# Self attention's rotation, softmax and filler work rearranged in a two-layer perceiver kernel

## What was changed

Seven things. The rotation reads queries and keys from PSUM, without ScalarE's copy. The exponential's result goes unnormalised into the product with the values; a second product of the same probabilities with a mask gives the sums, and VectorE divides behind both. The fills round the exponential are regrouped (b3k is gone, b5 gets a key chunk, m4 a value unit), and ScalarE does middle parts later in the b stages. GpSimd's two clears for the feed-forward stage wait for the rotation in place of the normalised rows. Four loads go behind the context rows on the sync queue. Clock-keeping matmuls read the zeros tile. Nine more of them stand between the first score blocks of the second cross attention.

```diff
-"b3": "vvv", "b3k": "vvkk", "b4": "h", "b5": "t", ... "m4": ""
+"b3": "vvkvv", "b4": "h", "b5": "tk", ... "m4": "v"
@@ sync
+            sp.dma_start(WE[:, 2 * D:], weight[:, 2 * D:]).then_inc(ready("weight_in"), 16)
+            sp.dma_start(RO[:, :], row).then_inc(ready("row_in"), 16)
+            sp.dma_start(CO[:, :], const).then_inc(ready("const_in"), 16)
+            sp.dma_start(BC[:, :], bconst).then_inc(ready("bconst_in"), 16)
             sp.dma_start(F12[:, 0, :], f1).then_inc(ready("f1_in"), 16)
@@ gpsimd
             next(powers)
-            gp.wait_ge(ready("xn"), 2)
+            gp.wait_ge(ready("rope0"), 1)
             gp.memset(c_in, 0.0).then_inc(ready("c_zeros"), 1)
             gp.memset(c_pg, 0.0).then_inc(ready("c_zeros"), 1)
@@ tensor
-                    pe.matmul(PS[:, bank, :], zeros[:, :], BC[:, 0:512], start=True, stop=True)
+                    pe.matmul(PS[:, bank, :], zeros[:, :], zeros[:, :].unsqueeze(1).to_broadcast([128, 4, 128]), start=True, stop=True)
...
-            pe.wait_ge(ready("bconst_in"), 16)
             keep_clock(8, 7)
...
             fill("b3")
-            fill("b3k")
-            pe.wait_ge(ready("pb"), 1)
+            pe.wait_ge(ready("eb"), 1)
...
-                mm = pe.matmul(PS[32 * c:32 * c + 32, 0, 0:128], b_v2[:, c * 32:c * 32 + 32], b_pt[:, c * 128:c * 128 + 128],
-                               start=True, stop=True)
+                for n, of_key in enumerate((b_v2, co("vmask"))):
+                    mm = pe.matmul(PS[32 * c:32 * c + 32, 3 * n, 0:128], of_key[:, c * 32:c * 32 + 32], b_pt[:, c * 128:c * 128 + 128],
+                                   start=True, stop=True)
...
                 if n % 2 == 0 and n < 12:
                     fill(f"m{n // 2}")
+                if n >= 4:
+                    keep_clock(1, 7)
@@ scalar
-            ac.dma_start(BC[:, :], bconst).then_inc(ready("bconst_in"), 16)
...
-                        middle_parts(sum(x in SPLIT_OF for x in range(SLOT_UNITS[slot][0])))
+                        behind = 2 if slot[0] == "b" else 0
+                        middle_parts(sum(x in SPLIT_OF for x in range(SLOT_UNITS[slot][0])) - behind)
...
-            ac.wait_ge(ready(f"ctxT_in{len(PIECES) - 1}"), 16)
-            ac.dma_start(WE[:, 2 * D:], weight[:, 2 * D:]).then_inc(ready("weight_in"), 16)
-            ac.dma_start(CO[:, :], const).then_inc(ready("const_in"), 16)
-            ac.dma_start(RO[:, :], row).then_inc(ready("row_in"), 16)
...
-            ac.wait_ge(ready("qkv_ps"), 1)
-            ac.activation(b_qk[0:T, :], PS[0:T, 0, 0:2 * D], ACT.Copy).then_inc(ready("qkv"), 1)
@@ vector
-            ve.wait_ge(ready("qkv"), 1)
+            ve.wait_ge(ready("qkv_ps"), 1)
+            qk_ps = PS[0:T, 0, 0:2 * D]
...
-            ve.wait_ge(ready("eb"), 1)
-            ve.tensor_reduce(b_sum, s3, X, ALU.add).then_inc(chain, one())
-            ve.tensor_scalar(b_sum, b_sum, 1e-8, None, ALU.add).then_inc(chain, one())
-            ve.reciprocal(b_rc, b_sum).then_inc(chain, one())
-            ve.tensor_tensor(out=s3, in0=s3, in1=bcast(b_rc, T, inner=True), op=ALU.mult).then_inc(ready("pb"), 1)
-            fill("b3k")
+            fill("b3")
             ve.wait_ge(ready("ob_ps"), 1)
...
+            half = [PS[:, 0:4:3, a * T:a * T + T] for a in range(2)]
+            ve.tensor_scalar(b_ot.rearrange("p (n t) -> p n t", n=2), half[1], co("amask")[:, 1:2], None, ALU.mult)
+            ve.scalar_tensor_tensor(out=on, in0=half[0], scalar=co("amask")[:, 0:1], in1=b_ot..., op0=ALU.mult, op1=ALU.add)
+            ve.tensor_scalar(b_ot[:, 0:T], b_on[:, T:2 * T], 1e-8, None, ALU.add)
+            ve.reciprocal(b_ot[:, T:2 * T], b_ot[:, 0:T])
+            ve.tensor_tensor(out=b_oT, in0=b_on[:, 0:T], in1=b_ot[:, T:2 * T], op=ALU.mult).then_inc(ready("oTb"), 1)
```

More of the change, by code:

```diff
@@ L63 @@
 ROW_PIECES = [(24, 33), (0, 8), (33, 41), (8, 16), (41, NT), (16, 24)]
-SLOTS = {"s0": "k", "s1": "k", "s2": "k", "a1": "h", "a2": "t", "a3": "kk", "b0": "v", "b1": "vvkk", "b2": "k", "b3": "vvv", "b3k": "vvkk", "b4": "h",
-         "b5": "t", "b6": "kbv", "c0": "v", "c1": "b", "c2": "v", "c3": "v", "c4": "v", "c5": "bbv", "c6": "v", "c7": "vvv",
-         "d0": "v", "d1": "v", "m0": "vv", "m1": "v", "m2": "v", "m3": "v", "m4": "", "m5": ""}
+SLOTS = {"s0": "k", "s1": "k", "s2": "k", "a1": "h", "a2": "t", "a3": "kk", "b0": "v", "b1": "vvkk", "b2": "k", "b3": "vvkvv", "b4": "h",
+         "b5": "tk", "b6": "kbv", "c0": "v", "c1": "b", "c2": "v", "c3": "v", "c4": "v", "c5": "bbv", "c6": "v", "c7": "vvv",
+         "d0": "v", "d1": "v", "m0": "vv", "m1": "v", "m2": "v", "m3": "v", "m4": "v", "m5": ""}
 UNITS, SLOT_UNITS, SLOT_STEPS = [], {}, {}
@@ L197, in cut @@
             return of[:, at[0] - n:at[0]]
-        b_qk, b_t1, b_t2, b_r = cut(256), cut(256), cut(256), cut(256)
-        b_kblk, b_s, b_pt, b_qrT, b_v2, b_oT, b_ot = cut(1024), cut(512), cut(512), cut(64), cut(128), cut(64), cut(64)
-        b_mx, b_sum, b_rc = cut(8), cut(8), cut(8)
+        b_t1, b_t2, b_r = cut(256), cut(256), cut(256)
+        b_kblk, b_s, b_pt, b_qrT, b_v2, b_oT, b_ot, b_on = cut(1024), cut(512), cut(512), cut(64), cut(128), cut(64), cut(128), cut(128)
+        b_mx = cut(8)
         c_lg, c_permT = scratch[:, 6016:6080], scratch[:, 6080:6144]
@@ L395, in fill @@
                     if kind == "b":
+                        pe.wait_ge(ready("bconst_in"), 16)
                         by_query = PS[:, bank, :].rearrange("p (h q) -> p q h", h=H)
@@ L418, in _ @@
             pe.wait_ge(ready("pool_set"), 2)
-            for _ in range(14):
-                pe.matmul(PS[:, 0, :], zeros[:, :], zeros[:, :].unsqueeze(1).to_broadcast([128, 4, 128]), start=True, stop=True)
+            keep_clock(14, 0)
             transpose_xn(pe, 0)
@@ L1085, in _ @@
             ve.wait_ge(ready("const_in"), 16)
-            ve.wait_ge(ready("qkv"), 1)
-            qk, t2 = (a.rearrange("p (h c two) -> p two h c", two=2, c=HD // 2) for a in (b_qk[0:T, :], b_t2[0:T, :]))
-            ve.tensor_tensor(out=b_t1[0:T, :].rearrange("p (h c) -> p h c", c=HD), in0=b_qk[0:T, :].rearrange("p (h c) -> p h c", c=HD),
+            ve.wait_ge(ready("qkv_ps"), 1)
+            qk_ps = PS[0:T, 0, 0:2 * D]
+            qk, t2 = (a.rearrange("p (h c two) -> p two h c", two=2, c=HD // 2) for a in (qk_ps, b_t2[0:T, :]))
+            ve.tensor_tensor(out=b_t1[0:T, :].rearrange("p (h c) -> p h c", c=HD), in0=qk_ps.rearrange("p (h c) -> p h c", c=HD),
                              in1=bcast(co("cos0", T), 2 * H), op=ALU.mult).then_inc(chain, one())
@@ L1113, in _ @@
             fill("b2")
-            ve.wait_ge(ready("eb"), 1)
-            ve.tensor_reduce(b_sum, s3, X, ALU.add).then_inc(chain, one())
+            fill("b3")
+            ve.wait_ge(ready("ob_ps"), 1)
+            on = b_on.rearrange("p (n t) -> p n t", n=2)
+            half = [PS[:, 0:4:3, a * T:a * T + T] for a in range(2)]
+            ve.tensor_scalar(b_ot.rearrange("p (n t) -> p n t", n=2), half[1], co("amask")[:, 1:2], None, ALU.mult).then_inc(chain, one())
             settle()
-            ve.tensor_scalar(b_sum, b_sum, 1e-8, None, ALU.add).then_inc(chain, one())
+            ve.scalar_tensor_tensor(out=on, in0=half[0], scalar=co("amask")[:, 0:1], in1=b_ot.rearrange("p (n t) -> p n t", n=2),
+                                    op0=ALU.mult, op1=ALU.add).then_inc(chain, one())
             settle()
-            ve.reciprocal(b_rc, b_sum).then_inc(chain, one())
+            ve.tensor_scalar(b_ot[:, 0:T], b_on[:, T:2 * T], 1e-8, None, ALU.add).then_inc(chain, one())
             settle()
-            ve.tensor_tensor(out=s3, in0=s3, in1=bcast(b_rc, T, inner=True), op=ALU.mult).then_inc(ready("pb"), 1)
-            fill("b3k")
-            ve.wait_ge(ready("ob_ps"), 1)
-            ve.tensor_scalar(b_ot, PS[:, 0, T:2 * T], co("amask")[:, 1:2], None, ALU.mult).then_inc(chain, one())
+            ve.reciprocal(b_ot[:, T:2 * T], b_ot[:, 0:T]).then_inc(chain, one())
             settle()
-            ve.scalar_tensor_tensor(out=b_oT, in0=PS[:, 0, 0:T], scalar=co("amask")[:, 0:1], in1=b_ot, op0=ALU.mult, op1=ALU.add)\
-                .then_inc(ready("oTb"), 1)
+            ve.tensor_tensor(out=b_oT, in0=b_on[:, 0:T], in1=b_ot[:, T:2 * T], op=ALU.mult).then_inc(ready("oTb"), 1)
             fill("b4")
```

## What the kernel has to compute

```python
x = x + L0_xattn(layernorm(x), ctx)          # one head, 6272 keys
x = x + L0_attn(layernorm(x))                # 16 heads of 8, rotary, causal
x = x + L0_ffn(layernorm(x))                 # tokens sent to 128 experts
x = x + L1_xattn(layernorm(x), ctx)          # 16 heads, 6272 keys, relative bias
x = x + L1_attn(layernorm(x))
x = x + L1_ffn(layernorm(x))                 # 64 experts, top 8

# L0_attn, the part the change rewrites
q, k = _rope(q, cos, sin), _rope(k, cos, sin)
scores = where(causal, einsum(q, k) * scale, min)
ex = exp(scores - max(scores))
attn = ex / (sum(ex) + 1e-08)
o = einsum(attn, v); out = o @ w_out.T + b_out
```

## Where the time went without the edit

| | before |
|---|---|
| median time | 215.39 us |
| the profiled execution: its time, its span | 214.59 us, 212.5 us |
| mean granted TensorE clock | 0.974 |
| PE, DVE, ACT, POOL busy | 191.7, 139.6, 98.2, 24.3 us |
| granted clock in the slice from 90.3 to 95.6 us | 0.5 |
| TensorE's wait for the last context rows (L476, 27.36 us) | 0.26 us |
| sum, add, reciprocal and multiply of the softmax (L1115 to L1121) | 50.56 to 52.42 us |

### Its profile

How to read it: one execution, slowest core, us unless ns; L and a number is a source line. 1 busy time by engine, 2 the same in 40 slices (tenths; PEclk the granted TensorE clock), 3 DMA queues, 4 the chain that set the end, 5 groups by cost and what they waited for, 6 DMA issues and landing times.

```text
span 212.5 us, 5403 instructions
## 1 busy us (share of the span) xinstructions
PE 191.7 (90%) x2232; PEld 122.1 (57%) x2232; DVE 139.6 (66%) x370; ACT 98.2 (46%) x205; POOL 24.3 (11%) x32
## 2 busy tenths in 40 slices
PE   7999979777769979799999999999999998888994
PEld 2435754425454956357686767676767873344373
DVE  2485445795582656989898989898985124754831
ACT  2246204637734544027575756666667560200840
POOL 3060002642462320000000000000000001001000
PEclk9999999999996999859999999999999999999999
DMA  6999996144753743767599968970000000000000
GB/s 228 403 330 340 345 432 241 31 166 174 170 185 131 163 166 123 223 181 200 163 354 253 219 153 258 393 319 3 3 2 3 3 3 0 0 0 3 0 0 6
DMA packets 15215, 33.83 MB, mean 159 GB/s; under 512 B 1992, under 2 KB 8456, under 8 KB 14409
## 3 DMA queue, kind: packets, MB, share of 16 engines
q1 hardware_dynamic: 14614, 32.23, 48.3%
q10 hardware_dynamic: 578, 1.27, 1.7%
HBM read 28.64 MB, written 4.85 MB: 158 GB/s over the span
## 4 chain that ended last, share of the span: by engine, by line
PE 45%; DVE 26%; issue 11%; SPq 7%; DMA 5%; ACT 4%; POOL 1%; POOLq 0%; DVEq 0%; ACTq 0%
DVE mx L1223 10%; PE PS L679 9%; PE PS L667 9%; PE PS L640 7%; SPq L252 6%; DMA ctxN<-ctx_n_dram 5%; PE PS L413 2%; PE PS L806 2%; DVE bias_tiles L994 2%; PE PS L408 1%; PE PS L570 1%; SPq L250 1%; PE PS L670 1%; PE PS L695 1%; ACT k_parts L846 1%
## 5 line engine op out<-in xcount | busy, mean ns | idle before, releaser
L923 ACT ACTIVATE f<-PS 128x512 f32<-128x512 f32 (+1 forms) x104 | 53.2, 573 | 35.5 <-PE PS L667 34.9
L1223 DVE TENSOR_REDUCE mx<-PS 128x1 f32<-128x512 f32 (+1 forms) x104 | 62.6, 651 | 7.1 <-PE PS L640 6.0
L679 PE MATMUL PS<-f,v_ones 128*17 128x128 f32 x784 | 27.5, 274 | 0.1
L679 PEld LDWEIGHTS PS<-f,v_ones 128*17 128x17 f32 x784 | 20.2, 97 | 4.6 <-issue 3.2
L667 PE MATMUL PS<-q_stacked,ctxN 99*128 99x128 bf16 x196 | 21.0, 225 | 1.0 <-DVE q_stacked L1203 0.8
L640 PE MATMUL PS<-ctxN,q_stacked 96*128 96x512 bf16 (+1 forms) x52 | 19.9, 406 | 1.5 <-DVE mx L1223 1.2
L667 PE MATMUL PS<-q_stacked,k_parts 99*128 99x128 bf16 x196 | 20.1, 219 | 0.8 <-DVE q_stacked L1203 0.5
L322 POOL TENSOR_TENSOR rstd<-vareps,first_sb 64x1 f32<-64x1 f32 x6 | 3.3, 545 | 142.7 <-DVE vareps L362 141.3
L667 PEld LDWEIGHTS PS<-q_stacked,ctxN 99*128 99x128 bf16 x196 | 14.2, 100 | 8.1 <-issue 3.6
L640 PE MATMUL PS<-k_parts,q_stacked 96*128 96x512 bf16 (+1 forms) x52 | 18.8, 369 | 0.0
L413 PE MATMUL PS<-weight_sb,ctxT 128*128 128x128 f32 x98 | 15.6, 292 | 3.1 <-DVE bias_tiles L994 2.8
(11 more groups left out here) (263 smaller groups left out, 276.6 us busy)
## 6 DMA issues: line engine op xcount, KB each, us to landing
f<-f_dram SPq DMA_DIRECT2D x2, 2048.0 KB, 12.8
ctxT<-ctx_t_dram SPq DMA_DIRECT2D x5, 512.0 KB, 7.2
ctxN<-ctx_n_dram SPq DMA_DIRECT2D x5, 512.0 KB, 10.2
ctxT<-up_dram SPq DMA_DIRECT2D x2, 1024.0 KB, 7.1
scratch<-down_dram SPq DMA_DIRECT2D x2, 1024.0 KB, 9.3
k_rows<-k_parts SPq DMA_DIRECT2D x3, 640.0 KB
k_parts<-k_rows SPq DMA_DIRECT2D x12, 144.0 KB
k_rows<-k_parts SPq DMA_DIRECT2D x3, 512.0 KB
```

Source lines behind the costliest of these rows:

```text
L679: mm = pe.matmul(PS[32 * i:32 * i + 17, 6 + hp % 2, 0:128], VX[:, 4 * g + i, hp, :], Pr[:, k % PROB_SLOTS, i * 128:i * 128 + 128], start=( ...
L923: ac.activation(Pr[:, k % PROB_SLOTS, 0:w], PS[:, MAX_BANKS + k % ST_BANKS, 0:w], ACT.Exp).then_inc(ready("probs"), 1)
L1223: ve.tensor_reduce(mx1[:, b, n:n + 1], PS[:, k % MAX_BANKS, 0:w], X, ALU.max).then_inc(ready("part_max"), 1)
```

## Expected

The prediction took the key rows' save and read-back chain, without slack, as the bound: 215.4 + 3.0 us for the late first save = 218.4. It predicted 218.2 us, range 215.8 to 220.2.

## Timing with the edit

Slower: a run takes 0.71% more time than it did.

| | before | after |
|---|---|---|
| median of 20 runs each, taken together | 216.48 us | 217.74 us |
| ratio after to before, 95% interval | | 1.0071 (1.0040 to 1.0101) |
| the profiled execution: time, span | 214.59, 212.5 us | 217.50, 215.4 us |
| mean granted TensorE clock in it | 0.974 | 0.958 |

What follows compares the result with a forecast made beforehand.

Steps and rivals of the forecast that it cites:

- The gain in self attention: Self attention: quicker rotation, shorter softmax and 0.3 us wait for context rows let scores start about 2 us earlier.
- the first save issues 3.0 us later, every later save and read-back with it: Key rows' transfers: GpSimd's clears wait for the rotation, delaying saves; tenth score block starts near 89.5 instead of 86.5.
- TensorE's bare wait: Second cross attention: TensorE idles about 5 us ahead of the tenth score block.
- the chain of transfers wholly without slack: Key rows' trip through device memory: save, wait, read back, three times on one queue, has no slack.
- The clock in the score blocks: Second cross attention: dummies end before the wait, clock falls as before (0.5 in the slice from 90.3 us), dummies win nothing.
- Because the transfers themselves run quicker: Key-row transfers: quicker runs from a later start swallow the save's delay, giving 211.5 us; faster by over 1% got 0.12.

## Looking back

### Why the prediction was right, and where it was not

**The main cause is the late first save.** GpSimd's two clears were made to wait for the rotation, and the key subtractions stand behind them. The first save of key rows therefore issued at 42.15 us in place of 39.70; three saves and read-backs run one after the other on one queue; and the tenth score block of the second cross attention, which needs the last one, kept TensorE waiting 1.86 us and started at 88.25 in place of 86.53 us. With that one wait put back the kernel took 0.991 of the time before; with only the save delayed again, by a wait on the sync queue that holds no compute engine, it took 1.0085, against 1.0071 for the whole change. In the profiled executions of these two, which both ran at 2.4 GHz from 70 to 104 us, the late save made the span 2.8 us longer (213.9 against 211.1). That the first save's delay goes through to a score block, and undoes what self attention wins, was forecast, and the forecast that the kernel gets slower was right.

**The gain in self attention.** Forecast: scores about 2 us earlier, from a quicker rotation, a shorter softmax and 0.3 us at the context rows. Self attention did end 2.3 us earlier (53.11 in place of 55.43), with the rotation's first product at 0.41 us as said. But 0.6 us of this was there on entering the stage (33.02 in place of 33.64), 0.3 of it already at 18 us, for a reason that stays open; and of what the rotation won, 1.4 us were lost before the exponential had ended, which came 9.95 us after the rotation in place of 8.59. Then the feed-forward stage took 1.8 us more, so the scores started only 0.5 us earlier. In that stage the clock stood at 1.2 GHz from 57.3 to 67.6 us in place of 64.8 to 68.1, which the prediction did not have; how much of the 1.8 us it explains stays open, since with more clock-keeping matmuls ahead and only 3.4 us at 1.2 GHz the stage still took 20.57 us, against 19.35 before the change. The 1.8 us did not set the start of the tenth block, as that waited for the transfer anyway.

**The step that failed is the size of the delay: "the first save issues 3.0 us later, every later save and read-back with it", added whole to the time.** The save was 2.45 us late, because the rotation ended at 38.64 and not 39.1, most of it by the greater lead on entry. Then the train of saves and read-backs did not carry it whole: from the second save to its read-back took 11.85 us after (58.89 to 70.74) and 13.21 us before (56.23 to 69.44), while that read-back took 0.88 us longer to issue, so the last one was issued 2.18 us late. Its rows were there 3.47 us after the issue in place of 3.90, and the block was 1.72 us late, not 3.0. TensorE's bare wait was 1.86 us where about 5 were forecast. Nor was the chain of transfers wholly without slack. VectorE reduces each block, and its twelve reductions behind the first, in the kernel before, ran without a break (start, us); in the changed kernel it stood idle ahead of the tenth:

```profile
82.71 6.86 DVE L1223 TENSOR_REDUCE mx<-PS 128x1 f32<-128x512 f32 x12 [0.47 <-PE PS L640]
...
88.68 2.08 DVE L1222 TENSOR_REDUCE mx<-PS 128x1 f32<-128x512 f32 x4 [1.63 <-PE PS L643]
```

So in the kernel before VectorE was behind when the tenth block came. The maximum over the blocks followed that block's start after 2.55 us (88.25 to 90.80) in place of 3.08 (86.53 to 89.61), and VectorE's copy of the first head pair's maxima came at 92.05, only 0.82 us late. The loss over all runs was 1.5 us, half of the 3.0, and so the change stayed within 1%, which was given 0.24, where slower by over 1% was given 0.64.

That the median of 217.74 us lies so near the forecast 218.2 is in part luck: the forecast set out from 215.4 us, the median of three runs, and twenty runs put the kernel before at 216.5.

**The clock in the score blocks.** Forecast: it falls as before, since the nine clock-keeping matmuls between the first score blocks end before the wait, and they win nothing. They were not seen to win: without them the changed kernel took 1.0022 (0.9980 to 1.0063) of the time before. But they do not end before the wait: five stand ahead of it (83.60 to 86.01 us) and four behind it (88.48 to 89.63). And the fall did not come as before, but six microseconds later, at 94.9 us, where TensorE has hardly a wait left to hide it. The copies of the maxima for the first two head pairs, in the kernel before:

```profile
91.23 0.23 DVE L1203 COPY q_stacked<-PS 3x128 bf16<-3x128 bf16 x1 [0.69 <-PE PS L653]
...
102.86 0.23 DVE L1203 COPY q_stacked<-PS 3x128 bf16<-3x128 bf16 x1
```

and in the changed kernel:

```profile
92.05 0.23 DVE L1202 COPY q_stacked<-PS 3x128 bf16<-3x128 bf16 x1 [0.31 <-PE PS L656]
...
105.78 0.23 DVE L1202 COPY q_stacked<-PS 3x128 bf16<-3x128 bf16 x1
```

and in the kernel with the clears' wait put back, which had no fall here:

```profile
89.93 0.23 DVE L1202 COPY q_stacked<-PS 3x128 bf16<-3x128 bf16 x1 [0.31 <-PE PS L656]
...
101.47 0.23 DVE L1202 COPY q_stacked<-PS 3x128 bf16<-3x128 bf16 x1
```

The two copies stand 11.54 us apart without a fall (the same with the save alone delayed), 11.63 with the fall of the kernel before (88.7 to 95.5 us), 11.94 in the changed kernel without the nine matmuls (87.9 to 98.1) and 13.73 with them (94.9 to 101.7). So it counts where the stretch at 1.2 GHz lies more than how long it is. The changed kernel's lag behind the kernel before grows from 0.82 to 2.92 us there, and stays to the end: of the 2.9 us in the profiled executions, 2.1 are this later fall. It is probably not in every run: the four of twenty with a mean granted clock of 0.975 or more took 215.0 to 216.5 us, the other undisturbed ones 216.5 to 218.2. The profiled total near the forecast 3.0 is thus a coincidence of two other terms, and the ratio over all runs is the better judge; the profiled execution of the kernel before, at 214.59 us, is also quicker than each of its twenty others.

**"Because the transfers themselves run quicker".** The way to the other side happened in part (13.21 to 11.85 us for the second save), but it was not nearly enough.

How much of the 1.5 us over all runs is the wait and how much the clock behind it stays open. That the late save is enough for a loss without any help of the clock is shown by the profiled executions without and with it, one of each, at 2.4 GHz from 70 to 104 us (2.8 us between them). The other six parts of the change together, with the clears' wait as before, gave 0.991; what each of them brings was not measured, but for the nine matmuls, which showed no gain.

### What to carry to other kernels

Before moving work behind another engine's result, look at what stands behind it in program order and follow that to the transfer queue: here a clear that nothing needed soon held the first link of a 46 us train of transfers with hardly any slack. A chain of "save, wait, read back" deserves the same care as the compute chain, and its first trigger should be the earliest work on its engine. And what a stage in front of such a chain wins is waited away where the chain's last transfer comes later than the work.

### What the runs showed of the hardware

An operation of VectorE on two SBUF inputs took far longer beside GpSimd's subtractions: 1.68 us against 0.42 for 64x256 (the same line in the kernel before, with only the clears' wait moved, so that it ran without a neighbour), and 2.65 us in that run against 0.69 in the changed kernel for 128x512. With one input in PSUM the 64x256 product took 0.41 us with the neighbour running. The Trainium skill, in "SBUF — State Buffer" under "SBUF: two separate sides", says that a VectorE operation with two SBUF inputs and a GpSimd one that reads SBUF exclude each other for the whole instruction; the numbers agree that the two did not run side by side. The 2.65 us are, however, more than the 0.69 us of its own and one subtraction of 1.12 us, so the wait went over more than one GpSimd instruction.

TensorE's granted clock fell to 1.2 GHz without any single long idle time ahead of it: before the fall at 57.3 us of the changed kernel the longest wait since 40 us was 1.39 us, amid several of 0.5 to 1 us. And nine short matmuls between the score blocks went with a fall at 95 us, where the same kernel without them had it at 88, in one profiled execution of each; they postponed it rather than prevented it.

The time of a save is not fixed: the same 1.5 MB took from 11.85 us (changed kernel) to 13.21 us (kernel before) from its issue to the next read-back's issue.
